# Broadcasting the decay rows of a state-space layer with a selector matmul into PSUM instead of a DMA through DRAM

## The diff under test

The DRAM round trip goes. VectorE splits each f32 decay into three bf16 parts that add up to it (`dt` step 3), TensorE turns the 24 rows of parts to `dAT` in bf16 (now slot 17, in the turn bank), and ScalarE copies them. In slots 0 to 3 a new step `dab` runs first: for each of two heads one matmul of the 24 rows with a 0/1 selector (`sel`, built once by GpSimd) puts the sum of that head's three parts on all 128 partitions of a PSUM bank. The scans read that bank instead of `m`; the step `dab` of the next slot waits for the scans of this one. One link between the short and the long scans goes.

```diff
--- before.py
+++ after.py
@@ -1510,6 +1510,7 @@
 DT_ROW = 64
 BC = DT_ROW + SH
 SEG = S + P
+PARTS = 3
 DOWN = 2.0 ** -20
 
 
@@ -1553,9 +1554,9 @@
         self.ln_ready = k.sem("ssm_ln_ready")
         self.da_ready = k.sem("ssm_da_ready")
         self.decay_ready = k.sem("ssm_decay_ready")
-        self.decay_written = k.sem("ssm_decay_written")
+        self.parts_ready = k.sem("ssm_parts_ready")
         self.dAT_ready = k.sem("ssm_dAT_ready")
-        self.decay_loaded = k.sem("ssm_decay_loaded")
+        self.dab_full = k.sem("ssm_dab_full")
         self.scan_done = k.sem("ssm_scan_done")
         self.g_full = k.sem("ssm_g_full")
         self.weight_done = k.sem("ssm_weight_done")
@@ -1581,6 +1582,7 @@
         self.skip = sb("skip", [P, FT])
         self.dt_bias = sb("dt_bias", [P, SH])
         self.norm_w = sb("norm_w", [P, FT])
+        self.sel = sb("sel", [PARTS * SH, SH, P], BF16)
 
     def load(self, sp):
         a = self.a
@@ -1626,7 +1628,8 @@
         self.s_da = sb("s_da", [P, SEQ_TILES, SH])
         self.s_decay = sb("s_decay", [P, SEQ_TILES, SH])
         self.s_rest = sb("s_rest", [P, SEQ_TILES, SH])
-        self.dAT = sb("dAT", [SH, S])
+        self.parts = sb("parts", [P, SEQ_TILES, PARTS, SH], BF16)
+        self.dAT = sb("dAT", [PARTS * SH, 2, S], BF16)
         self.m = sb("m", [P, SH, SEG])
 
         n = SEQ_TILES * INNER // D
@@ -1692,8 +1695,8 @@
         if what == "feat":
             pe.wait_ge(m.xT_ready, t + 1)
             if i == 0:
-                if begun(t - 1):
-                    pe.wait_ge(moe.combT_ready, t - 1)
+                if begun(t):
+                    pe.wait_ge(m.dAT_ready, t)
             else:
                 pe.wait_ge(m.feat_ready, 3 * t + 1)
             for f in (0, 1):
@@ -1724,11 +1727,14 @@
                               start=(c == 0), stop=(c == KD - 1))
             last.then_inc(m.gate_full, 1)
         if what == "turn_dA":
-            pe.wait_ge(m.decay_ready, t + 1)
-            if begun(t):
-                pe.wait_ge(m.dAT_ready, t)
-            for j in range(SEQ_TILES):
-                last = turn(k.bank[0:SH, DECAY_BANK, j * P:(j + 1) * P], m.s_decay[:, j, :], k.ident[:])
+            pe.wait_ge(m.parts_ready, t + 1)
+            if begun(t):
+                pe.wait_ge(moe.combT_ready, t)
+            else:
+                pe.wait_ge(m.xT_ready, 2)
+            to = to.bitcast(BF16)
+            for j in range(SEQ_TILES):
+                last = turn(to[0:PARTS * SH, j * P:(j + 1) * P], m.parts[:, j].rearrange("p a h -> p (a h)"), k.ident_b[:])
             last.then_inc(m.dAT_full, 1)
         if what == "turn_c":
             pe.wait_ge(m.silu_ready, t + 1)
@@ -1750,6 +1756,15 @@
                 last = mm(k.bank[:, G_BANK, SEG + j:SEG + j + 1], m.square[:, 0, j * P:(j + 1) * P], m.one[:],
                           start=True, stop=True)
             last.then_inc(m.out_full, 1)
+        if what == "dab":
+            n = 4 * t + i
+            pe.wait_ge(m.dAT_ready, t + 1)
+            if begun(n):
+                pe.wait_ge(m.scan_done, n)
+            for h in (0, 1):
+                last = mm(k.bank[:, DECAY_BANK, h * S:(h + 1) * S], m.sel[:, 2 * i + h, :], m.dAT[:, par, :],
+                          start=True, stop=True)
+            last.then_inc(m.dab_full, 1)
         if what == "gmat":
             pe.wait_ge(m.bc_ready, t + 1)
             if begun(t):
@@ -1778,7 +1793,7 @@
             last.then_inc(m.y_full, 1)
 
     pe.wait_ge(m.loaded, m.LOADS)
-    pe.wait_ge(m.tables_step, 1)
+    pe.wait_ge(m.tables_step, 2 + PARTS)
     pe.wait_ge(m.w_out_ready, 1)
     return step
 
@@ -1825,9 +1840,9 @@
             activation(m.gate[:, par, 2 * i:2 * i + 2, :].rearrange("p f t -> p (f t)"), at, ACT.Silu).then_inc(m.gate_ready, 1)
         if what == "turn_dA":
             act.wait_ge(m.dAT_full, t + 1)
-            if begun(t):
-                act.wait_ge(m.decay_written, 16 * t)
-            copy(m.dAT[:], k.bank[0:SH, DECAY_BANK, 0:S]).then_inc(m.dAT_ready, 1)
+            if begun(4 * (t - 1)):
+                act.wait_ge(m.dab_full, 4 * (t - 1))
+            copy(m.dAT[:, par, :], at.bitcast(BF16)[0:PARTS * SH, 0:S]).then_inc(m.dAT_ready, 1)
         if what == "conv" and i == 0:
 
             act.wait_ge(m.feat_ready, 3 * t + 3)
@@ -1915,6 +1930,15 @@
 
             link(stt(m.s_da[:], m.s_dt[:], DOWN, rows(m.neg_a), ALU.mult, ALU.mult))
             ts(m.s_da[:], m.s_da[:], -200.0 * DOWN, 1.0 / DOWN, ALU.max, ALU.mult).then_inc(m.da_ready, 1)
+        if what == "dt" and i == 3:
+            dve.wait_ge(m.decay_ready, t + 1)
+            if begun(t):
+                dve.wait_ge(m.dAT_full, t)
+
+            link(v.tensor_copy(m.parts[:, :, 0, :], m.s_decay[:]))
+            link(tt(m.s_rest[:], m.s_decay[:], m.parts[:, :, 0, :], ALU.subtract))
+            link(v.tensor_copy(m.parts[:, :, 1, :], m.s_rest[:]))
+            tt(m.parts[:, :, 2, :], m.s_rest[:], m.parts[:, :, 1, :], ALU.subtract).then_inc(m.parts_ready, 1)
         if what == "conv" and i > 0:
 
             dve.wait_ge(m.tap_ready, t + 1)
@@ -1935,14 +1959,14 @@
                           m.s_dt[:, j, :].unsqueeze(2).to_broadcast([P, SH, SHD]), ALU.mult)
             last.then_inc(m.xdt_ready, 1)
         if what == "scan":
-            if i == 0:
-                dve.wait_ge(m.decay_loaded, 16 * t + 16)
-            heads = [m.m[:, 2 * i + h, :] for h in (0, 1)]
-            for to in heads:
-                last = v.tensor_tensor_scan(to[:, S:SEG], to[:, P:S], m.delta[:, 0:P], 0.0, ALU.mult, ALU.add)
-            link(last)
-            for to in heads:
-                last = v.tensor_tensor_scan(to[:, 0:S], to[:, 0:S], m.delta[:], 0.0, ALU.mult, ALU.add)
+            dve.wait_ge(m.dab_full, 4 * t + i + 1)
+            if begun(2 * t):
+                dve.wait_ge(m.y_full, 2 * t)
+            for h in (0, 1):
+                base = k.bank[:, DECAY_BANK, h * S:(h + 1) * S]
+                to = m.m[:, 2 * i + h, :]
+                v.tensor_tensor_scan(to[:, 0:S], base, m.delta[:], 0.0, ALU.mult, ALU.add)
+                last = v.tensor_tensor_scan(to[:, S:SEG], base[:, P:S], m.delta[:, 0:P], 0.0, ALU.mult, ALU.add)
             last.then_inc(m.scan_done, 1)
         if what == "weight":
             dve.wait_ge(m.g_full, t + 1)
@@ -2008,8 +2032,13 @@
 
     g.memset(m.delta[:], 0.0)
     g.memset(m.one[:], 1.0).then_inc(m.tables_step, 1)
-    pool.wait_ge(m.tables_step, 1)
-
+    g.memset(m.sel[:], 0.0).then_inc(m.tables_step, 1)
+    pool.wait_ge(m.tables_step, 2)
+
+    for part in range(PARTS):
+        g.affine_select(out=m.sel[:], in_=m.sel[:], compare_op=ALU.not_equal, fill=1.0, base=-part * SH,
+                        pattern=[[-1, SH], [0, P]], channel_multiplier=1).then_inc(m.tables_step, 1)
+        pool.wait_ge(m.tables_step, 3 + part)
     g.affine_select(out=m.delta[:], in_=m.delta[:], compare_op=ALU.not_equal, fill=1.0, base=0,
                     pattern=[[-1, S]], channel_multiplier=1).then_inc(m.tables, 1)
     pool.wait_ge(m.loaded, m.LOADS)
@@ -2026,20 +2055,6 @@
         if what == "post" and i == 0:
             pool.wait_ge(m.post_var, t + 1)
             g.tensor_tensor(m.prstd[:], m.pmv[:, :, 1], k.minus_half[:, 0:SEQ_TILES], ALU.pow).then_inc(m.post_rstd, 1)
-
-    return step
-
-
-def ssm_sync(k, m, sp):
-
-    def step(what, t, par, i):
-        if what == "decay_out":
-            sp.wait_ge(m.dAT_ready, t + 1)
-            sp.dma_start(k.decay_rows[par], m.dAT[:]).then_inc(m.decay_written, 16)
-        if what == "decay_in":
-            sp.wait_ge(m.decay_written, 16 * t + 16)
-            src = k.decay_rows[par].unsqueeze(0).to_broadcast([P, SH, S])
-            sp.dma_start(m.m[:, :, 0:S], src).then_inc(m.decay_loaded, 16)
 
     return step
 
@@ -2134,6 +2149,7 @@
         self.ssm.buffers(sb)
         self.moe.buffers(sb)
 
+    FIRST = {n: ((0, "dab", n),) for n in range(4)}
     THEN = (
         ((0, "gmat", 0), (0, "scan", 0), (0, "weight", 0), (2, "c_fetch", 0)),
         ((1, "feat", 0), (0, "scan", 1), (0, "weight", 1), (-1, "comb_in", 2)),
@@ -2150,9 +2166,9 @@
         ((1, "turn_c", 1), (0, "m_norm", 1), (1, "dt", 2), (2, "c_norm", 0)),
         ((0, "m_turn", 0), (2, "norm", 0)),
         ((0, "m_logits", 0), (1, "table", 2), (0, "m_exp", 0), (2, "norm", 1)),
-        ((1, "turn_dA", 0), (1, "decay_out", 0), (2, "turn_x", 0), (0, "m_route", 0)),
-        ((1, "decay_in", 0), (0, "m_turn_c", 0), (0, "comb_out", 0)),
-        ((1, "xdt", 0), (0, "comb_in", 0), (0, "comb_in", 1)),
+        ((2, "turn_x", 0), (0, "m_route", 0)),
+        ((0, "m_turn_c", 0), (0, "comb_out", 0), (1, "dt", 3)),
+        ((1, "turn_dA", 0), (1, "xdt", 0), (0, "comb_in", 0), (0, "comb_in", 1)),
     )
 
     def period(self, t, par):
@@ -2164,7 +2180,7 @@
 
         for n in range(N):
             (h_of, h), (down_of, down) = earlier(n - 1), earlier(n - self.LAG)
```

(19 more changed lines are left out.)

## What the kernel has to compute

```python
def _L1_attn_ref(hidden_states, W_in, conv_w, conv_b, A_log, D_skip, dt_bias, norm_w, W_out):
    ...
    dt = jax.nn.softplus(dt + dt_bias)
    A = -jnp.exp(A_log)
    dA = jnp.exp(dt * A)                      # decay: one number for each token and head (8 heads)
    ...
    def step(h, inp):
        x_t, B_t, C_t, dt_t, dA_t = inp
        h = h * dA_t[:, :, None, None] + (dt_t[:, :, None] * x_t)[..., None] * B_t[:, None, None, :]
        y = jnp.einsum('bhpn,bn->bhp', h, C_t)
        return (h, y)
    _, ys = jax.lax.scan(step, h0, (xs, Bs, Cs, dts, dAs))
    ...
x = L0_attn_x
...
x = x + _layernorm(_L1_attn_ref(_layernorm(x, axis=-1), ...), axis=-1)
x = x + _layernorm(_L1_ffn_ref(_layernorm(x, axis=-1), ...), axis=-1)
```

## Where the time went without the edit

| | |
|---|---|
| median of 3 runs | 1964.3 us (1962.86 to 1965.24) |
| the profiled execution's own time | 1962.86 us |
| its span in the profile | 1961.1 us |
| TensorE busy (PE) | 1831.5 us, 93% |
| VectorE busy (DVE) | 1264.7 us, 64% |
| ScalarE busy (ACT) | 763.2 us, 39% |
| GpSimd busy (POOL) | 422.5 us, 22% |
| bytes moved by DMA | 137.87 MB, 70 GB/s over the span |

### Profiler output for the unedited kernel

One profiled execution on the slowest core, in us unless ns is written; L12 is line 12 of the kernel. 1 busy time (PEld: TensorE's weight loads), 2 busy tenths in 40 slices (PEclk: granted clock), 3 DMA queues, 4 the chain that ended last, 5 costly groups with the idle time before them and its releaser, 6 DMA issues.

```text
span 1961.1 us, 33597 instructions
## 1 busy us (share of the span) xinstructions
PE 1831.5 (93%) x9969; PEld 1414.6 (72%) x9987; DVE 1264.7 (64%) x3621; ACT 763.2 (39%) x1479; POOL 422.5 (22%) x708
## 2 busy tenths in 40 slices
PE   5999999979989999667999999999999999999998
PEld 3566666547776666445888888888888888888886
DVE  3677677527432222368778877887787778777843
ACT  1466666543223333234433343334333333433321
POOL 1244334331763444300100110011001100110000
PEclk9899999879998999867999999999999999999999
DMA  9900000001332333252012202220222022112210
GB/s 359 220 6 1 0 0 1 1 1 38 114 108 84 94 94 93 81 199 81 25 63 87 82 16 76 87 81 6 87 85 63 25 86 81 46 46 71 66 49 11
DMA packets 92119, 137.87 MB, mean 70 GB/s; under 512 B 18548, under 2 KB 76148, under 8 KB 91508
## 3 DMA queue, kind: packets, MB, share of 16 engines
q1 hardware_dynamic: 85108, 117.83, 19.0%
q0 software_dynamic: 6912, 18.92, 2.7%
HBM read 98.51 MB, written 38.22 MB: 70 GB/s over the span
## 4 chain that ended last, share of the span: by engine, by line
PE 45%; issue 38%; DVE 9%; POOL 4%; ACT 2%; DMA 1%; another core or an unknown queue 1%; DVEq 0%; SPq 0%; POOLq 0%; ACTq 0%
PE bank L599 6%; PE bank L184 5%; PE bank L1151 4%; PE bank L620 4%; PE bank L1216 3%; PE bank L1109 2%; PE bank L548 2%; PE bank L193 2%; PE bank L1157 2%; PE bank L1244 2%; PE bank L1139 2%; PE bank L559 1%; PE bank L610 1%; PE bank L1202 1%; PE bank L528 1%
## 5 line engine op out<-in xcount | busy, mean ns | idle before, releaser
L184 PE MATMUL bank<-moe_xT,up_w 128*128 128x256 f32 x2304 | 546.1, 380 | 0.0
L184 PEld LDWEIGHTS bank<-moe_xT,up_w 128*128 128x128 f32 x2304 | 438.7, 191 | 60.0
L227 ACT ACTIVATE moe_silu<-bank 128x256 f32<-128x256 f32 x288 | 110.4, 383 | 575.6 <-PE bank L184 572.4
L193 PE MATMUL bank<-down_w,moe_hT 128*128 128x256 f32 x1152 | 304.0, 387 | 3.5 <-ACT moe_y L230 2.1
L193 PEld LDWEIGHTS bank<-down_w,moe_hT 128*128 128x128 f32 x1152 | 207.1, 190 | 37.0 <-issue 6.4
L1390 DVE TENSOR_REDUCE q_slots<-bank 128x4 f32<-128x1024 f32 (+1 forms) x96 | 117.7, 1226 | 82.2 <-PE bank L1151 81.6
L1298 ACT ACTIVATE probs<-bank 128x1024 f32<-128x1024 f32 x96 | 98.1, 1022 | 100.4 <-PE bank L1157 100.4
L599 PE MATMUL bank<-up_w,moe_xT 128*128 x320 | 116.8, 488 | 0.7 <-ACT moe_xT L663 0.6
L794 DVE TENSOR_TENSOR moe_h<-moe_silu,bank 128x176 f32<-128x176 f32 x80 | 27.0, 338 | 138.8 <-issue 86.4
L1151 PE MATMUL bank<-kT,qT 16*128 16x256 f32 (+1 forms) x1024 | 115.3, 353 | 0.2 <-issue 0.2
L294 DVE TENSOR_TENSOR moe_hT<-moe_silu,bank 128x256 f32<-128x256 f32 x256 | 107.7, 421 | 8.8
(11 more groups left out here) (287 smaller groups left out, 3181.5 us busy)
## 6 DMA issues: line engine op xcount, KB each, us to landing
up_w<-comb_rows SPq DMA_DIRECT2D x32, 768.0 KB, 6.0
m<-decay_rows SPq DMA_DIRECT2D x16, 1024.0 KB, 4.9
comb_got<-results SPq DMA_DIRECT2D x16, 768.0 KB, 7.7
moe_rows<-sorted_in SPq DMA_DIRECT2D x80, 128.5 KB
sorted_in<-zero SPq DMA_DIRECT2D x10, 1024.0 KB, 9.5
down_w<-comb_rows SPq DMA_DIRECT2D x16, 512.0 KB, 8.4
up_w<-in_up SPq DMA_DIRECT2D x2, 3168.0 KB, 15.0
up_w<-in_up SPq DMA_DIRECT2D x2, 2304.0 KB, 11.9
```

Source lines behind the costliest of these rows:

```text
L184: last = mm(k.bank[:, UP_BANK + i % 3, half * S:(half + 1) * S], m.w_up[:, c, at + half * m.inter:at + (half + 1) * m.inter], m.xT[:, par, ...
L193: last = mm(k.bank[:, SUM_BANK, j * D:(j + 1) * D], m.hT[:, i % 3, j * P:(j + 1) * P], m.w_down[:, m.expert(i), :], start=(i == 0 and j == ...
L227: nc.scalar.activation(m.silu[:, i % 3, :], k.bank[:, UP_BANK + i % 3, 0:S], ACT.Silu).then_inc(m.silu_ready, 1)
```

## Measured

The edit cost 1.7% of the run time.

The changed kernel takes 2000.7 us (median; 1998.57 to 2004.96) against 1964.8 us for the kernel before, run beside it: a ratio of 1.0173, 95% interval 1.0153 to 1.0193. It is slower by about 35 us.

The account below looks back on a forecast made before the run. TensorE was taken to bound the changed part: 1.1 to 1.9 us more for each of 15 sequences, 17 to 28 us, less 1 us at the start, about +19 us in sum; predicted 1983 us, range 1972 to 1994.

Parts of the forecast that it names:

- TensorE bounds this part: Joint pipeline: TensorE sets the end, busy 128.35 of 129 us at clock 1.00 in the window 1278 to 1407 us.
- the removed DMA traffic: Round trip of the decay rows through DRAM: it runs beside TensorE's work, so removing it was given nothing.
- The columns of the new matmuls: TensorE, four times two bf16 matmuls of 256 columns: 0.11 to 0.13 us each, 0.9 to 1.0 us per sequence.
- The detours beyond their columns: TensorE's changes to few rows: 0.1 to 0.4 us each beyond columns; 0.3 to 1.0 us taken for four, being shorter.
- The transposes of the decays: TensorE's transposes of the decays in bf16 instead of f32: some 0.1 us given back per sequence.
- The new waits: TensorE's waits on scans and dAT: nearly free, as scans end before the next slot and a `down` covers the copy.
- The start: Start of the joint part: gate matmuls no longer stand behind turn_dA; 1 us gained, at most 4.
- the second sequence's norm: VectorE at the start, behind the same convolutions: soon holds the first scan, so the gain there was put at 1 us.

## Looking back

### Why the prediction named the right direction and the right place, but too little time

**The main cause of the loss.** TensorE sets the pace of the joint pipeline, and the change gives it 2.22 us more work in each of its periods of 66.66 us. Four times in a period it now leaves its stream of 128-row f32 matmuls for two matmuls of 24 rows, and each detour costs 0.52 us: 0.10 us ahead, 0.32 for the pair, 0.10 behind. With eight such matmuls per sequence added to the kernel before, DMAs and waits untouched, nearly all of the loss in a period came back (ratio 1.0174, 2.07 us per period, against 1.0173 and 2.22 for the change). With the operands of the changed kernel widened to 128 rows by zeros, a detour fell to 0.22 us and the period by 1.02 us, to a ratio of 1.012. More than half of a detour is thus the change of the number of rows, not arithmetic.

The Trainium skill states in "TensorEngine Tiling (Array Packing)", section "Key Properties", that changing the tiling mode drains TensorE. These runs are in keeping with it, if 24 rows count as another mode than 128, which no trace names: 0.10 us are lost on either side with 24 rows and none with 128. The Trainium skill, in "TensorE: Matmul & The Clock Gate", section "Why this matters for your kernels", has a matmul of 32 rows take the time of one of 128. For eight in a row that is nearly so (0.12 us each against 0.11); for a lone pair between 128-row neighbours the measurement decides otherwise, 0.32 against 0.22 us, and 0.52 with both edges.

**A smaller part lies at the start.** From GpSimd's first record of the joint part to the first scan the profiled executions took 46.0 us before and 50.8 us after the change. 1.65 us of these 4.8 are the building of the selector on GpSimd, which holds VectorE's first step on a sequence until 6.0 us instead of 4.3. Another 2.8 us are the first matmuls of TensorE in that part, whose code is unchanged: the second group of the feature matmuls ran at a granted clock of 0.50 (1.2 GHz) where it had 1.00 (2.4 GHz) before, and took 3.8 us instead of 2.0 to the copy behind it; the group after it took 2.0 instead of 1.1. Chance has a share in this: of three kernels that were the one before plus some small matmuls on constants, one ran this second group at 0.50 as well and two at 1.00; the changed kernel with 128 rows ran it at 0.50. What every execution loses here, no run shows.

**Step by step.**

- TensorE bounds this part, and the removed DMA traffic is worth nothing: right. TensorE was busy 128.5 of 129 us at clock 1.00 afterwards as well, and the kernel that kept its DMAs and got the extra matmuls took 1998.9 us, the changed one 2000.7.
- The columns of the new matmuls, put at 0.9 to 1.0 us per sequence: nearly right, a little high. 256 columns instead of 16 made 0.19 us per pair, and the 128-row pair takes 0.22: 0.8 to 0.9 us for four.
- The detours beyond their columns, put at 0.3 to 1.0 us for four: this is the step that failed, the term of the sum that was mis-sized, and about 0.5 us of it went into the sum on the ground that "the new ones are shorter". Measured: 0.52 less 0.22 us, 0.30 each and 1.2 us for four; with 16 columns instead of 256 a detour still cost 0.33 us. What a detour costs beyond its columns does not shrink with its matmuls, it is paid by the change. The f32 matmuls of 16 rows in the kernel before had shown 0.1 to 0.4 us for one detour; four times that, undiscounted, gives 0.4 to 1.6 us and would have held the measured value.
- The transposes of the decays, said to give 0.1 us back: wrong in sign. Two bf16 transposes of 24 columns take 0.21 us, as the f32 ones did (0.22), and another 0.2 us are lost around them. What makes these two dear, their type or their 24 output partitions, was not tried: f32 transposes to 8 or 16 partitions lose nothing, but f32 matmuls of 128 rows to 64 output partitions, which both kernels have, lose 0.1 us on either side as well (in the kernel before `up` takes 1.82 us to them, 1457.47 to 1459.29, and the `down` behind them 0.97, 1460.74 to 1461.71).
- The new waits, called nearly free: right in the full pipeline, where the added matmuls alone account for 2.07 of 2.22 us. They are not free where TensorE has slack: when the expert matmuls have just begun, it idles 0.54 us before the transposes of the decays (at 913.7 us) and 0.45 us before the first broadcast behind them. And once the detours are cheap, with 128 rows, the second broadcast of about every second period waits 0.2 to 0.5 us for the scans.
- The start, put at 1 us gained: wrong in sign. The first gate matmul did come earlier, 28.8 us after the start of the joint part instead of 31.1, but the first scan came 4.8 us later. From the first dt step (`s_u`) to the first scan it took 22.2 us, before 21.9, so the earlier gates gained nothing; the second sequence's norm held the scan, as the prediction had feared. The rest was lost ahead of that step: the selector, which the prediction had no term for, and the clock.

Added up with what was measured, 4 x 0.52 + 0.19 = 2.27 us per sequence, 15 sequences give 34 us; the prediction had about 1.3 us, 19 us with the start. That 34 us lies so near the 35 us by which the span grew is in part luck: the joint part grew by 39.5 us, and the unchanged stages ahead were 4.5 us shorter in that execution.

### What to carry to other kernels

Before adding small matmuls to a full TensorE, look in the trace for what it does around existing ones of another shape, and charge every excursion its edges, however few columns it has: here 0.3 us for a change to 24 rows and back, the slower pace of a lone pair included. Then either keep the number of rows of the neighbours (the zero rows cost no time in the period, and cut its loss from 2.22 to 1.20 us and the ratio from 1.0173 to 1.012) or gather the small ones in one place (eight together lost 1.18 us, four pairs 2.07). Traffic that no engine waits for is no saving, and moving it to the engine that sets the pace turns it into time. And before two profiles are laid side by side by the clock of their spans, take off what the unchanged stages ahead differ by.

### What the runs showed of the hardware that was not expected

- The edge costs are the same for 16 columns and for 256: 0.10 us ahead and 0.10 behind, and a pair takes 0.13 us with 16 columns and 0.32 with 256.
- The mix of bf16 and f32 costs nothing at 128 rows: `down` 0.86, pair 0.22, `up` 1.73 us.
- f32 matmuls of 128 rows to 64 output partitions show the same 0.1 us on either side, so the number of rows is not the only shape that is paid for.
- The stages ahead of the change, whose code is the same in all kernels, ended between 818.0 and 829.7 us in the six profiles (the first GpSimd record of the last stage), and the kernel before itself ranged from 1958 to 1971 us. The length of a period is the sharper measure for a change of this size.
